# A four-layer graph network on 8 cores: where bv and the last layer's rstd are applied, and a new order of all engines

**Trace summary.** One profiled execution on the slowest core, in us unless ns is written; L12 is line 12 of the kernel. 1 busy time (PEld: TensorE's weight loads), 2 busy tenths in 40 slices (PEclk: granted clock), 3 DMA queues, 4 the chain that ended last, 5 costly groups with the idle time before them and its releaser, 6 DMA issues. The chain is left out here.

```text
span 186.6 us, 4526 instructions; the slowest of 8 cores (183.7 to 186.6 us)
## 1 busy us (share of the span) xinstructions
PE 177.4 (95%) x1427; PEld 152.5 (82%) x1427; DVE 150.2 (81%) x562; ACT 132.5 (71%) x431; POOL 96.4 (52%) x133
## 2 busy tenths in 40 slices
...
GB/s 146 245 288 306 335 307 73 0 0 4 2 4 0 7 0 0 2 4 0 0 0 0 4 0 5 2 0 0 4 0 4 0 0 2 5 0 0 4 112 112
DMA packets 4982, 9.20 MB, mean 49 GB/s; under 512 B 608, under 2 KB 3424, under 8 KB 4576
## 3 DMA queue, kind: packets, MB, share of 16 engines
...
...
## 5 line engine op out<-in xcount | busy, mean ns | idle before, releaser
L978 ACT ACTIVATE probs<-probs,negtop 128x128 f32<-128x128 f32 x64 | 24.9, 404 | 2.5 <-DVE negtop L661 2.5
L661 DVE CUSTOM_DVE_ANT_0 probs<-bank,hide 128x128 f32<-128x128 f32 x96 | 21.6, 283 | 2.2 <-PE bank L1290 1.7
L477 POOL TENSOR_TENSOR probs<-probs,rsum 128x512 f32<-128x512 f32 x8 | 8.3, 1042 | 28.2 <-DVE rsum L768 28.2
L470 POOL TENSOR_TENSOR probs<-probs,rsum 128x512 f32<-128x512 f32 x16 | 16.4, 1043 | 5.2 <-DVE rsum L685 5.1
L1180 PE MATMUL bank<-wout_hi,headsT_hi 128*128 128x256 f32 x64 | 18.6, 291 | 0.0
L443 POOL TENSOR_TENSOR x_all<-x_all,rows 128x512 f32<-128x512 f32 x12 | 15.7, 1321 | 5.2 <-DVE hn L558 4.4
L1180 PE MATMUL bank<-wout_hi,headsT_lo 128*128 128x256 f32 x64 | 18.0, 281 | 0.0
L1180 PE MATMUL bank<-wout_lo,headsT_hi 128*128 128x256 f32 x64 | 18.0, 281 | 0.0
L546 DVE BATCH_NORM_STATS2 st<-x_all 128x6 f32<-128x256 f32 x32 | 12.3, 414 | 6.0 <-DMA x_all<-in_x 4.8
L1381 PE MATMUL bank<-probsT,whs 128*128 128x128 f32 x128 | 16.6, 277 | 0.0
L1381 PEld LDWEIGHTS bank<-probsT,whs 128*128 128x128 f32 x128 | 15.6, 191 | 0.8 <-DVE whs L762 0.2
...
## 6 DMA issues: line engine op xcount, KB each, us to landing
...
```

Of the source, the lines that this page charges most:

```text
L470: nc.gpsimd.tensor_tensor(probs0[:, p, r], probs0[:, p, r], rsum0[:, p, r, :].unsqueeze(2).broadcast_to([N, 4, N]), ALU.mult).then_inc(don ...
L661: return nc.vector.tensor_tensor_reduce(dst, src, hide, scale=-1.0, scalar=-HIDE, op0=ALU.add, op1=ALU.min, accum_out=negated_top)
L978: last = nc.scalar.activation(probs0[:, p, r, i, :], probs0[:, p, r, i, :], ACT.Exp, bias=negtop0[:, p, r, i:i + 1], scale=-1.0, accum_out ...
```

**Old kernel.**

| | before |
|---|---|
| median of 3 runs | 188.32 us (188.21 to 188.43) |
| profiled execution: its own time, its span | 188.35 us, 186.6 us |
| spans of the 8 cores | 183.7 to 186.6 us |
| busy: TensorE (PE) | 177.4 us, 95% |
| busy: VectorE (DVE) | 150.2 us, 81% |
| busy: ScalarE (ACT) | 132.5 us, 71% |
| busy: GpSimd (POOL) | 96.4 us, 52% |

**Computes.**

```python
h = relu(layernorm(x)); x = x + attention(h, adj, Wq, bq, Wk, bk, Wv, bv, Wo, bo)   # 8 heads, masked softmax
h = relu(layernorm(x)); x = x + deg * (h @ Wi.T + b) + adj @ (h @ Wj.T)
h = relu(layernorm(x)); x = x + layernorm(gat_ffn(h)) * gamma + beta                # 4 GAT heads, one output head, FFN
h = relu(layernorm(x)); X = h @ W                                                   # last layer
x = x + concat(softmax_masked(leaky(X a0 + (X a1).T)) @ X, X)
```

**Change tried.** bv is loaded as a row on all partitions and added by VectorE when it copies v out of PSUM; `bias0` and `bo_row` are gone, and ScalarE takes no v step. In the last layer the normalisation before the transpose subtracts the mean alone, and ScalarE multiplies by rstd when it copies the projection out of PSUM (`h4`). The two warm-up blocks get 9 and 4 products. All four lists are new; their beginnings, and the end of GpSimd's, are shown.

```diff
-KEEP_WARM = (12, 8)
+KEEP_WARM = (9, 4)
...
-        warm.0@7 turn_h:0@0 turn_adj:0@1 warm.1@7 project_q:0@2 turn_h:1@3 project_k:0@4 bias0:0@5 turn_h:2@6
-        scores0:0@7012<turn_h:0,turn_adj:0,project_q:0 scores0.1:0 turn_h:3@4<project_k:0 project_k:1@3<turn_h:1
-        project_q:1@0<scores0.1:0 project_v:1@5<bias0:0 project_v:0@1<scores0.2:0 wh_f:0@3<project_k:1
-        project_q:3@2<scores0.3:0 scores0:1@0457<project_q:1,turn_h:3,project_v:1,scores0:0 scores0.1:1 turn0.2:0@3<wh_f:0
...
+        warm.0@6 turn_h:0@0 turn_adj:0@1 warm.1@6 project_q:0@2 project_k:0@3 turn_h:1@4 project_v:0@5
+        scores0:0@6701<turn_h:0,turn_adj:0 scores0.1:0 turn_h:2@2<project_q:0 turn_h:3@3<project_k:0
+        project_k:1@5<project_v:0 project_v:1@4<turn_h:1 project_q:1@7<scores0.1:0 wh_f:0@6<scores0:0
+        project_v:2@0<scores0.2:0 turn_wf:0@5<project_k:1 scores0:1@1236<scores0.3:0,turn_h:2,turn_h:3,wh_f:0 scores0.1:1
...
 "vector":
-        stats:0 moments:0 masks:0 norm:0 wqkv_lo:0 h_lo:0 bq:0 stats:1 moments:1 stats:2 norm:1 moments:2 stats:3 moments:3
-        norm:2 norm:3 h_lo:1 top0.1:0 bo_row:0 top0.2:0 late_masks:0 top0.3:0 h_lo:3 v:1 rsum0.2:0 top0:0 wf_rows:0 h_lo:2
-        rsum0.1:0 v:0 rsum0.3:0 rsum0:0 top0.3:1 top0.2:1 top0:1 probsT0:0 probsT0.2:0 top0.1:1 rsum0.2:1 probsT0.1:0
...
+        stats:0 moments:0 bq:0 masks:0 norm:0 wqkv_lo:0 h_lo:0 stats:1 moments:1 stats:2 norm:1 moments:2 stats:3 moments:3
+        norm:2 norm:3 v:0 h_lo:1 top0.1:0 top0:0 top0.2:0 k:1 rsum0.1:0 top0.3:0 h_lo:2 h_lo:3 wf_rows:0 rsum0.2:0
+        late_masks:0 v:1 rsum0:0 rsum0.3:0 top0.1:1 probsT0.1:0 top0.3:1 probsT0:0 probsT0.2:0 rsum0.1:1 top0:1 top0.2:1
...
 "gpsimd":
-        norm.2:2 bias.2:2 probs2:1 probs2.1:1 rstd.2:3 bias.2:3 probs2:2 probs2.1:2 probs2:3 probs2.1:3 out_b.1:0 out_b:1
-        y_rstd:0 x2:0 y_rstd.1:0 rstd.3:0 y_rstd:1 x2:1 rstd.4:0 y_rstd.1:1 rstd.3:1 norm.3:1 rstd.4:1 y_rstd:2 y_rstd.1:2
-        out_b:3 x3_right:0 x3_right:1 rstd.3:2 rstd.4:2 norm.4:2 y_rstd:3 y_rstd.1:3 x3_right.1:0 x3_right.1:1 rstd.3:3
-        rstd.4:3 x3_right:2 x3_right.1:2 x3_right:3 x3_right.1:3""",
+        norm.2:3 bias.2:3 probs2:1 probs2.1:1 probs2:2 probs2.1:2 probs2:3 probs2.1:3 y_rstd:0 rstd.3:0 y_rstd.1:0 x2.1:0
+        out_b.1:1 y_rstd:1 rstd.4:0 x2:1 y_rstd:3 rstd.3:1 y_rstd.1:1 norm.3:1 rstd.3:3 x3_right:0 rstd.4:1 y_rstd.1:2
+        y_rstd:2 x3_right:1 rstd.4:2 norm.3:2 x3_right.1:1 y_rstd.1:3 rstd.3:2 x3_right.1:0 rstd.4:3 x3_right:2 x3_right:3
+        x3_right.1:2 x3_right.1:3""",
...
+            sp.dma_start(bv_row[:, 0, :], arg["bv_row"].partition_broadcast(N)).then_inc(loaded["bv_row"], 16)
...
             def norm(g, part):
                 graphs = normed(part)
                 xs = x_group(g)[:, graphs, :]
+                if part >= 3:
+                    pool.wait_ge(*after("moments", g, part))
+                    nc.gpsimd.tensor_tensor(hn[:, g, graphs, :], xs, mv[:, g, graphs, 0:1].broadcast_to(list(xs.shape)), ALU.subtract).then_inc(done["norm"], 1)
+                    return
                 pool.wait_ge(*after("rstd", g, part))
                 nc.gpsimd.tensor_tensor(hn[:, g, graphs, :], xs, mv[:, g, graphs, 0:1].broadcast_to(list(xs.shape)), ALU.subtract).then_inc(link["norm"], 1)
...
             def norm(g, part):
+                if part >= 3:
+                    c = part - 3
+                    dve.wait_ge(*after("moments", g, part))
+                    nc.vector.tensor_scalar(hn[:, g, c, :], x_all[:, g * G + c, :], mv[:, g, c, 0:1], None, ALU.subtract).then_inc(done["norm"], 1)
+                    return
                 dve.wait_ge(*after("rstd", g, part))
-                for c in range(G)[normed(part)]:
+                for c in range(G):
                     last = nc.vector.tensor_scalar(hn[:, g, c, :], x_all[:, g * G + c, :], mv[:, g, c, 0:1], rstd[:, g, c:c + 1],
                                                    ALU.subtract, ALU.mult)
...
-            def bo_row_step(g, part):
-                dve.wait_ge(*after("bias0", 0))
-                dve.wait_ge(loaded["rows"], 16)
-                nc.vector.tensor_tensor(bo_row[:, 0, :], bank_of["bias0", 0, 0][0][:, 0:D], bo_row[:, 0, :], ALU.add).then_inc(done["bo_row"], 1)
...
-                nc.vector.tensor_copy(flat(v1[:, p]), bank_of["project_v", 0, g][0][:, :]).then_inc(done["v"], 1)
+                dve.wait_ge(loaded["bv_row"], 16)
+                nc.vector.tensor_tensor(v1[:, p].rearrange("p c h d -> p c (h d)"), bank_of["project_v", 0, g][0][:, :].rearrange("p (c d) -> p c d", c=G),
+                                        bv_row[:, :, :].broadcast_to([N, G, D]), ALU.add).then_inc(done["v"], 1)
...
-            def v_step(g, part):
-                p = g % 2
-                act.wait_ge(*after("project_v", g))
-                if g >= 2:
-                    act.wait_ge(*after("attend0", g - 2))
-                nc.scalar.copy(flat(v1[:, p]), bank_of["project_v", 0, g][0][:, :]).then_inc(done["v"], 1)
...
-                nc.scalar.copy(h4[:, p, c, :], bank_of["project4", c, g][0][:, 0:F3 + 2]).then_inc(done["h4"], 1)
+                act.wait_ge(*after("rstd", g, 3 + c))
+                nc.scalar.activation(h4[:, p, c, :], bank_of["project4", c, g][0][:, 0:F3 + 2], ACT.Copy, scale=rstd[:, g, c:c + 1]).then_inc(done["h4"], 1)
...
-            def bias0(g, part, banks):
-                pe.wait_ge(loaded["woT"], 16)
-                pe.wait_ge(loaded["cols"], 16)
-                for k in range(KC):
-                    last = nc.tensor.matmul(banks[0][:, 0:D], bv_c[:, k:k + 1].broadcast_to([N, N]), woT[:, k, :], start=k == 0, stop=k == KC - 1)
-                last.then_inc(done["bias0"], 1)
```

More of the change, by code:

```diff
@@ L56 @@
[L56 to L100, removed]
@@ L101 @@
-        attend4:3@7<turn4:2 attend4.1:3@6<turn4.1:2""",
-    "vector": """
-        stats:0 moments:0 masks:0 norm:0 wqkv_lo:0 h_lo:0 bq:0 stats:1 moments:1 stats:2 norm:1 moments:2 stats:3 moments:3
-        norm:2 norm:3 h_lo:1 top0.1:0 bo_row:0 top0.2:0 late_masks:0 top0.3:0 h_lo:3 v:1 rsum0.2:0 top0:0 wf_rows:0 h_lo:2
-        rsum0.1:0 v:0 rsum0.3:0 rsum0:0 top0.3:1 top0.2:1 top0:1 probsT0:0 probsT0.2:0 top0.1:1 rsum0.2:1 probsT0.1:0
[L106 to L110, removed]
-        norm.2:1 moments.1:3 top2.1:0 rsum2:0 own1:2 rsum2.1:0 own1.1:2 h_lo.2:1 x1:2 stats.2:2 moments.2:2 factors2:1
-        h_lo.1:3 heads_elu:0 whs:1 heads_elu.1:0 heads_lo:0 top2:1 heads_lo.1:0 own1.1:3 h_lo.2:2 whs.1:1 rsum2:1 top2.1:1
-        own1:3 probsT2:1 x1:3 rsum2.1:1 heads_elu.3:0 factors2:2 heads_elu.2:0 whs.2:1 stats.2:3 heads_lo.2:0 moments.2:3
-        heads_lo.3:0 top2:2 norm.2:3 whs:2 top2.1:2 rsum2:2 heads_elu.1:1 h_lo.2:3 rsum2.1:2 heads_lo.1:1 factors2:3
-        heads_elu.3:1 heads_lo.3:1 wh2_f:0 top2:3 wh2_f.1:0 heads_elu:1 wh2.1:0 whs.2:3 rsum2:3 heads_lo:1 top3:0 whs.3:3
-        rsum3:0 heads_elu.2:1 top2.1:3 heads_lo.2:1 top3.1:0 heads_elu.1:2 rsum3.1:0 heads_elu:2 heads_lo.1:2 heads_lo:2
-        wh2_f:1 wh2:1 rsum2.1:3 heads_elu.3:2 heads_elu.2:2 heads_lo.3:2 whs:3 top3:1 probsT2.1:3 heads_lo.2:2 out_elu:0
-        rsum3:1 out_elu.1:0 wh2_f.1:1 heads_elu:3 heads_lo:3 heads_elu.1:3 heads_elu.2:3 heads_lo.1:3 heads_lo.2:3
-        heads_elu.3:3 wh2_f:2 wh2:2 top3.1:1 heads_lo.3:3 out_elu:1 rsum3.1:1 wh2_f.1:2 top3:2 wh2.1:2 rsum3:2 wh2_f:3
-        top3.1:2 rsum3.1:2 out_elu.1:1 top3:3 y_stats:0 y_moments:0 y_norm:0 y_stats.1:0 rsum3:3 y_moments.1:0 y_norm.1:0
-        stats.3:0 y_stats:1 moments.3:0 y_moments:1 x2.1:0 y_norm:1 stats.4:0 norm.3:0 moments.4:0 y_stats.1:1 out_elu.1:2
-        y_moments.1:1 out_elu:2 y_norm.1:1 stats.3:1 moments.3:1 norm.4:0 wh2_f.1:3 x2.1:1 stats.4:1 moments.4:1 top3.1:3
-        y_stats:2 y_moments:2 rsum3.1:3 norm.4:1 y_norm:2 y_stats.1:2 x2:2 y_moments.1:2 stats.3:2 out_elu:3 moments.3:2
-        y_norm.1:2 out_elu.1:3 x2.1:2 stats.4:2 moments.4:2 norm.3:2 top4:0 y_stats:3 y_moments:3 rsum4:0 y_norm:3 top4:1
-        y_stats.1:3 y_moments.1:3 x2:3 rsum4:1 stats.3:3 y_norm.1:3 moments.3:3 x2.1:3 top4.1:0 stats.4:3 top4.1:1
-        moments.4:3 rsum4.1:0 norm.3:3 x3:1 rsum4.1:1 x3:0 norm.4:3 x3.1:0 top4:2 x3.1:1 top4.1:2 rsum4:2 rsum4.1:2 top4:3
-        top4.1:3 x3:2 rsum4:3 x3.1:2 rsum4.1:3 x3:3 x3.1:3""",
@@ L148 @@
-    "gpsimd": """
-        rstd:0 wqkv_lo.1:0 wqkv_lo.2:0 rstd:1 rstd:2 rstd:3 woT_lo:0 w1_lo:0 bias:0 bias:2 bias:3 bias:1 probs0.2:0
-        probs0.1:0 probs0:0 probs0.3:0 wh_lo:0 probs0.2:1 probs0.1:1 wout_lo:0 probs0.3:1 probs0:1 probs0:2 rstd.1:0
-        probs0.3:2 probs0.2:2 bias.1:0 probs0.1:2 probs0.2:3 rstd.1:1 probs0.3:3 bias.1:1 probs0.1:3 probs0:3 rstd.2:0
-        bias.2:0 rstd.1:2 norm.1:2 bias.1:2 rstd.2:1 bias.2:1 probs2:0 rstd.1:3 probs2.1:0 norm.1:3 rstd.2:2 bias.1:3
-        norm.2:2 bias.2:2 probs2:1 probs2.1:1 rstd.2:3 bias.2:3 probs2:2 probs2.1:2 probs2:3 probs2.1:3 out_b.1:0 out_b:1
```

(101 more changed lines are left out.)

50 lines of the change are left out of this document (19 added, 31 removed).

**Predicted.** It took TensorE's queue order to bound the start, TensorE, VectorE and ScalarE the middle, and GpSimd's chain the end: 188.3 - 1.5 (start) - 0.8 (end) = 186.0 us, between 183.8 and 188.5.

**Effect.** The kernel now needs 1.4% more time.

| | before | after |
|---|---|---|
| median | 188.37 us (188.21 to 188.43) | 191.02 us (190.37 to 191.55) |
| ratio, 95% interval | | 1.0141 (1.0106 to 1.0176): slower |
| profiled execution: its own time, slowest span | 188.35 us, 186.6 us | 191.29 us, 189.5 us |
| busy TensorE, VectorE, ScalarE, GpSimd | 177.4, 150.2, 132.5, 96.4 us | 175.2, 149.9, 129.3, 92.7 us |

A forecast was written before the change was run, and what follows sets the result against it.

The forecast's parts named there:

- The first scores near 16.8 us, 2.6 us earlier: Start of kernel: bias product removed, k projection in TensorE's 2.09 us wait, four fewer warm-up products; scores near 16.8, before 19.41.
- I let 1.5 us of it survive: Part of the 2.6 us early gain kept in the total, as nearly full VectorE takes one more v step.
- The end gains 0.8 us: End of kernel: GpSimd's chain loses 1.8 us; about 0.8 us is left after ScalarE's, VectorE's and TensorE's shares.
- The scale on ScalarE rides on a copy that is there already: Last layer: ScalarE's multiplication by rstd is part of an existing copy; no separate time was given for it.
- A badly placed entry stalls TensorE strictly in its order: Stretch where TensorE never rests: one badly placed entry in the rewritten queues stalls an engine, undoing the gain; 190 us.
- the other side: The strongest way to a slower kernel, by stalls in the rewritten queues: 190 us; slower by over 0.2% had chance 0.18.
- three gaps of 2.09 us: Three TensorE idle gaps like the early wait for the second layer-norm part, said to undo the gain and more: 190 us.

**Why the prediction was wrong.**

The prediction was 186.0 us, faster; measured were 191.0 us, 1.4% slower. The main cause is one line of the change: the load that brings the 1 KB row bv to all 128 partitions reads the same row of HBM 128 times on each core, and the loads queued behind it land later, among them whT (1 MB of weights). Where nothing but its source was changed, to 128 separate rows with the same bytes at the same place in the queue, the kernel took 187.85 us, a ratio to before of 0.9962 (0.9938 to 0.9987) in place of 1.0141 (1.0106 to 1.0176). Landing of whT, issue plus time to landing, on the eight cores:

| kernel | whT lands, us | time, us | ratio to before |
|---|---|---|---|
| before | 22.0 to 23.6 | 188.37 | 1 |
| the change | 25.3 to 27.7 | 191.02 | 1.0141 (1.0106 to 1.0176) |
| the change, bv from 128 rows of HBM | 22.3 to 23.9 | 187.85 | 0.9962 (0.9938 to 0.9987) |
| the change, no load and no adding of bv | 22.7 to 24.2 | 187.55 | 0.9972 (0.9955 to 0.9989) |
| step lists of before, the changed arithmetic | 26.1 to 27.2 | 189.35 | 1.0049 (1.0025 to 1.0074) |
| step lists of before, the changed arithmetic, no load and no adding of bv | 22.6 to 24.1 | 188.38 | 1.0011 (0.9993 to 1.0028) |

The lists decide what a late whT costs. With the step lists of before, the load and the adding cost about 0.7 us (ratio 1.0049 against 1.0011), with the new ones about 3.2 us (1.0141 against 0.9972). In both, `wh_f`, TensorE's step that reads whT, stands behind the same six projections and in front of the second group's scores; but the new lists bring TensorE there sooner, with less warm-up and less idle time ahead of it, by 1.8 us in the mean of the eight cores. So it waits longer for the late load: 3.1 us in the mean, and 1.0 us with the lists of before. On the slowest core it idled 3.91 us, about until whT landed, and then worked at a granted clock of 0.55 to 0.60: from the start of `wh_f` to the end of the second group's scores it took 6.7 us (27.24 to 33.94), and 4.0 us (26.20 to 30.19) on the slowest core where bv came from 128 rows. The section "HAM oscillation — how this bites in real kernels" of the Trainium skill's page "TensorE: Matmul & The Clock Gate" tells of the same pattern: TensorE waits for a DMA, its clock falls back, and the next products start slow; the trace agrees, with 16 products in 1.94 us against 1.07.

The load of bv also held up the first scores. ScalarE waits for another load behind it, woT, before it makes the first keys: 0.6 to 4.9 us on the eight cores, and 0.9 to 2.6 us with bv from 128 rows; the first scores start in the mean at 16.9 us, and at 15.9 us with bv from 128 rows.

Point by point:

- *The first scores near 16.8 us, 2.6 us earlier.* Right on the slowest core, with 16.46 in place of 19.41; in the mean of the eight cores the gain was 1.6 us, and 2.6 us where bv came from 128 rows. The bias product, the shorter warm-up and the k projection in the idle time paid as reckoned, and the load of bv took a part of it back.
- *I let 1.5 us of it survive.* This is the step that failed. It weighed VectorE's work against the gain, and left out what the lists wait for: the load queue. The added load of bv had no term in the sum, and it cost about 3.2 us. Nor did the sum look at the next entry that needs a load. The trace of before held both numbers: on its slowest core whT landed at 22.1 us and `wh_f` ran at 26.73, a slack of 4.6 us, and on the eight cores the slack was 1.6 to 4.6 us. The new lists spent it, and the load pushed whT past it.
- *The end gains 0.8 us, since GpSimd loses 1.8 us of its chain.* Too much, together with the 1.5 us. With bv read from 128 rows the whole change gains about 0.7 us (ratio 0.9962), front and end together; the sum had 2.3. In that kernel the second group's scores start 3.6 us earlier than before in the mean of the eight cores, so most of the early gain is lost later; where, and what the end alone brings, no run tells.
- *The scale on ScalarE rides on a copy that is there already.* Nearly: the copy with the scale takes 370 ns, the plain copy took 268, eight times. The adding of bv is free in VectorE's time: 680 ns, the copy was 679.
- *A badly placed entry stalls TensorE strictly in its order.* The mechanism named for the other side, one entry that stalls the whole list, is the right one, but it was looked for from 60 us on, where TensorE never rests; it struck at 23 us, at an entry that kept its place. Its 190 us lies near the measured 191.0 by luck: three gaps of 2.09 us in full would add 6.3 us to the 186.0 and give 192.3, and what came was mainly one gap, of 3.91 us on the slowest core.

What stays open: whether the order of the output stores costs anything. With the stores in the order in which the results are finished the ratio was 1.0110 (1.0078 to 1.0143), which overlaps with 1.0141 (1.0106 to 1.0176). And moving the steps that wait for whT, wh and ffn1 further back gave 195.13 us: the third group's scores then waited 3.39 us for another step, which used up the early gain, and some 4 us more were lost behind them, at a place that is not shown. So what the wait for whT costs by itself was not measured by a run of its own.
